# Layer 1's mixture of slots: dispatch weights normalised by slot before they are turned, and a new order on four engines

### What does this kernel compute?

```python
xn = rms_norm(x, gamma_x)
se = rms_norm(slot_embeds, gamma_slot)
logits = jnp.einsum('bsd,etd->bset', xn, se)
dispatch = jax.nn.softmax(logits, axis=1)          # over the tokens of a sequence
slots = jnp.einsum('bsd,bset->betd', xn, dispatch)
h = jax.nn.gelu(slots @ w1, approximate=False)
processed = h @ w2
combine = jax.nn.softmax(logits.reshape(b, s, e * t), axis=-1)   # over the slots
out = jnp.einsum('bnd,bsn->bsd', processed.reshape(b, e * t, d), combine)
```

### Which lines change?

- The logits are copied to SBUF negated, with their minimum by slot. ScalarE makes the exponentials there, slots in the partitions, and adds them up by slot in the same instructions.
- VectorE divides them by these sums. The shares are turned by TensorE, and ScalarE copies them to SBUF as the dispatch weights.
- The product of xn and the shares has slots as columns, so that the slots need neither division nor turn. The column of ones in xn, slots_n and its turns, slot_peak, slot_shift and their product go away.
- The peak by token comes from the minimum over the four chunks of slots (chunk_peak), turned into bank 7, the mix's; before it was a reduction over the 512 turned logits of each token.
- The copy of processed moves from VectorE to ScalarE.
- All four engines get a new order within the step.

```diff
-        xn = bufs("xn", [P, NT, N129])
+        xn = bufs("xn", [P, NT, D])
-        peak_turned = banks[:, 5, 0:P // 2].bitcast(BF16)
-        token_turned = banks[:, 1, 0:P // 2].bitcast(BF16)
+        peak_turned = banks[:, 7, 0:T // 2].bitcast(BF16)
+        token_turned = banks[:, 7, T // 2:T // 2 + P // 2].bitcast(BF16)
...
 TensorE: what goes
-                        for s in range(SC):
-                            last = pe.transpose(banks[:, 6, s * P:(s + 1) * P], slots_n[ub][:, s, :], ident)
...
-                        pe.transpose(peak_turned[0:SC, :], slot_peak[uf][:, :], ident_bf[:, :]
...
-                        for j in range(NT):
-                            last = pe.matmul(banks[:, 4 + j, :], ones_bf[0:SC, :],
-                                             slot_shift[uf][:, :, :].rearrange("c s p -> c (s p)"),
-                                             start=False, stop=True, skip_group_check=True)
...
-                            dst = banks[:, 4 + s // 2, P + (s % 2) * N129:P + (s % 2 + 1) * N129]
-                            for j in range(NT):
-                                last = pe.matmul(dst, dispatch[uf][:, j, s * P:(s + 1) * P], xn[uf][:, j, :],
-                                                 start=(j == 0), stop=(j == NT - 1))
...
 TensorE: what comes, and the order of a full step
+                    def turn_chunk_peak():
+                        pe.wait_ge(S["chunk_peak_ready"][uf], nf * 2 + uf + 1)
+                        if b:
+                            pe.wait_ge(S["gelu_ready"][ub], nb * HC + HC)
+                        for j in range(NT):
+                            last = pe.transpose(peak_turned[:, j * P:(j + 1) * P],
+                                                chunk_peak[uf][:, j * P:(j + 1) * P], ident_bf[:, :])
+                        last.then_inc(S["chunk_peak_turned"][uf], 1)
+                    def turn_shares(half):
+                        pe.wait_ge(S["shares_ready"][uf], nf * 2 + half + 1)
+                        if b:
+                            pe.wait_ge(S["slots_cols_ready"][ub], nb + 1)
+                            pe.wait_ge(S["dispatch_ready"][ub], nb * NT + NT)
+                        for j in range(NT):
+                            for s in (2 * half, 2 * half + 1):
+                                last = pe.transpose(banks[:, 4 + j, s * P:(s + 1) * P],
+                                                    slot_exps[uf][:, s, j * P:(j + 1) * P], ident)
+                    def make_slots():
+                        pe.wait_ge(S["dispatch_ready"][uf], nf * NT + NT)
+                        for j in range(NT):
+                            last = pe.matmul(banks[:, 4, :], xn[uf][:, j, :], dispatch[uf][:, j, :],
+                                             start=(j == 0), stop=(j == NT - 1))
+                        last.then_inc(S["slots_ready"][uf], 1)
...
+                        queries_keys_values()
+                        turn_xn()
+                        hidden(0)
+                        hidden(1)
+                        slot_logits(0)
+                        slot_logits(1)
+                        hidden(2)
+                        hidden(3)
+                        keys_times_values()
+                        turn_queries()
+                        process(0)
+                        attention()
+                        process(1)
+                        turn_chunk_peak()
+                        process(2)
+                        turn_token_peak()
+                        process(3)
+                        turn_attention()
+                        turn_shares(0)
+                        shift_logits()
+                        attention_out()
+                        turn_shares(1)
+                        mix()
+                        turn_xb()
+                        make_slots()
...
 ScalarE
+                    def slot_exponentials(s):
+                        act.wait_ge(S["minus_logits_ready"][uf], (nf * 2 + uf) * SC + s + 1)
+                        act.activation(slot_exps[uf][:, s, :], minus_logits[uf][:, s, :], ACT.Exp,
+                                       scale=-1.0, bias=minus_top[uf][:, s:s + 1], accum_out=slot_sums[uf][:, s:s + 1]
+                                       ).then_inc(S["slot_exps_ready"][uf], 1)
+                    def dispatch_rows(j):
+                        act.wait_ge(S["shares_turned"][uf], nf * 2 + uf + 1)
+                        act.activation(dispatch[uf][:, j, :], banks[:, 4 + j, :], ACT.Copy
+                                       ).then_inc(S["dispatch_ready"][uf], 1)
+                    def slot_columns():
+                        act.wait_ge(S["slots_ready"][uf], nf + 1)
+                        act.activation(slots_cols[uf][:, :], banks[:, 4, :], ACT.Identity, scale=gx_col[:, 0:1]
+                                       ).then_inc(S["slots_cols_ready"][uf], 1)
...
 VectorE
+                    def negate(s):
+                        dve.wait_ge(S["by_slot_ready"][uf], nf * 2 + s // 2 + 1)
+                        dve.tensor_scalar(minus_logits[uf][:, s, :], by_slot(s), -1.0, 3e38, ALU.mult, ALU.min,
+                                          accum_out=minus_top[uf][:, s:s + 1]).then_inc(S["minus_logits_ready"][uf], 1)
+                    def pair_chunks():
+                        cf.step(dve.tensor_tensor(chunk_pair[uf][:, :, :], minus_logits[uf][:, 0:2, :],
+                                                  minus_logits[uf][:, 2:4, :], ALU.min))
+                    def normalise_shares(half, inverted):
+                        chunks = slice(2 * half, 2 * half + 2)
+                        cf.wait(inverted)
+                        dve.tensor_tensor(slot_exps[uf][:, chunks, :], slot_exps[uf][:, chunks, :],
+                                          slot_inv[uf][:, chunks].unsqueeze(2).to_broadcast([P, 2, T]), ALU.mult
+                                          ).then_inc(S["shares_ready"][uf], 1)
+                    def token_peaks():
+                        dve.tensor_reduce(token_peak[uf][:, :], peak_turned.rearrange("p (j s) -> p j s", j=NT),
+                                          AX, ALU.min).then_inc(S["token_peak_ready"][uf], 1)
```

More of the change, by code:

```diff
@@ L1557, in keep_busy, with turn_xn, queries_keys_values @@
                             for _ in range(times):
[L1558 to L1575, removed]
+                                pe.matmul(banks[:, 6, :], ident, slot_cols[:, :], start=True, stop=True)
+                    def turn_xn():
                         pe.wait_ge(S["xn_ready"][uf], nf * NT + NT)
[L1577 to L1580, removed]
+                        turn(banks[:, 5, :], xn, uf, "xn_turned")
+                    def queries_keys_values():
                         pe.wait_ge(S["xb_cols_ready"][ua], na + 1)
@@ L1595, in step, with hidden, turn_queries @@
                             pe.wait_ge(S["combine_ready"][ub], nb + 1)
-                        for s in range(SC):
+                        for s in (2 * half, 2 * half + 1):
                             last = pe.matmul(by_slot(s), slot_cols[:, s * P:(s + 1) * P], xn_cols[uf][:, :],
                                              start=(s % 2 == 0), stop=False, skip_group_check=True)
[L1600 to L1608, removed]
-                        pe.transpose(peak_turned[0:SC, :], slot_peak[uf][:, :], ident_bf[:, :]
[L1610 to L1614, removed]
+                        last.then_inc(S["by_slot_ready"][uf], 1)
+                    def hidden(c):
+                        if c == 0:
+                            pe.wait_ge(S["slots_cols_ready"][ub], nb + 1)
+                        if c == 1:
+                            pe.wait_ge(mix_read, nb * 2 + ub + 1)
+                        if c >= 2:
+                            pe.wait_ge(S["gelu_ready"][ub], nb * HC + c - 1)
+                        pe.matmul(banks[:, 6 + c % 2, :], ffn_w1[:, c * P:(c + 1) * P], slots_cols[ub][:, :],
+                                  start=True, stop=True).then_inc(S["hid_ready"][ub], 1)
+                    def turn_queries():
                         pe.wait_ge(S["q_rows_ready"][ua], na * NT + NT)
@@ L1633, in step, with turn_attention, attention_out @@
                         last.then_inc(S["att_ready"][ua], 1)
-                    if f:
-                        pe.wait_ge(S["slot_shift_ready"][uf], nf * 2 + uf + 1)
-                        pe.wait_ge(S["slot_logits_ready"][uf], nf * SC + SC)
-                        for j in range(NT):
[L1638 to L1648, removed]
+                    def turn_attention():
                         pe.wait_ge(S["att_rows_ready"][ua], na * 2 + ua + 1)
                         turn(banks[:, 0, :], att, ua, "att_turned")
[L1651 to L1654, removed]
+                    def attention_out():
                         pe.wait_ge(S["att_cols_ready"][ua], na * 2 + ua + 1)
@@ L1668, in step, with turn_xb @@
[L1668 to L1679, removed]
```

(212 more changed lines are left out.)

247 lines of the change are left out of this document (126 added, 121 removed).

### What does the profiler show before the change?

One profiled execution on the slowest core, in us unless ns is written; L12 is line 12 of the kernel. 1 busy time (PEld: TensorE's weight loads), 2 busy tenths in 40 slices (PEclk: granted clock), 3 DMA queues, 4 the chain that ended last, 5 costly groups with the idle time before them and its releaser, 6 DMA issues.

```text
span 693.1 us, 14723 instructions
## 1 busy us (share of the span) xinstructions
PE 615.5 (89%) x3979; PEld 498.6 (72%) x3980; DVE 468.3 (68%) x1567; ACT 361.7 (52%) x803; POOL 268.1 (39%) x546
## 2 busy tenths in 40 slices
PE   4489999888762999999787999999999999999995
PEld 3377788776652999999445777778777777787773
DVE  4799998999533555455246677777787777777642
ACT  3479887898541544444013554554455545554452
POOL 1334766677564121210334333433344334432201
PEclk9699999999785999999999999999999999999998
DMA  5181122111014877775100000000000000000000
GB/s 148 33 244 47 54 65 72 53 53 55 31 61 155 253 232 231 236 235 174 28 8 8 9 17 17 9 8 15 15 15 15 15 15 8 12 12 9 9 8 16
DMA packets 39170, 46.73 MB, mean 67 GB/s; under 512 B 5152, under 2 KB 30816, under 8 KB 39136
## 3 DMA queue, kind: packets, MB, share of 16 engines
q1 hardware_dynamic: 35232, 39.24, 18.6%
q0 software_dynamic: 3328, 6.82, 3.4%
q10 hardware_dynamic: 576, 0.26, 0.1%
HBM read 34.58 MB, written 7.80 MB: 61 GB/s over the span
## 4 chain that ended last, share of the span: by engine, by line
PE 39%; DVE 8%; issue 2%; POOL 1%; ACT 0%; DMA 0%; DVEq 0%; POOLq 0%; ACTq 0%
PE banks L1564 8%; PE banks L1570 5%; PE banks L1699 5%; PE banks L1686 4%; PE banks L1598 4%; PE banks L1584 3%; DVE token_peak L1945 2%; PE banks L1546 2%; PE banks L1630 1%; PE banks L1664 1%; PE banks L1692 1%; DVE moments_e L1853 1%; PE banks L1620 1%; PE banks L1590 1%; DVE summed_e L1938 1%
## 5 line engine op out<-in xcount | busy, mean ns | idle before, releaser
L463 PE MATMUL banks<-xg_cols,w 128*128 128x128 f32 x624 | 77.3, 278 | 0.3 <-ACT xg_cols L497 0.3
L490 ACT ACTIVATE gate<-banks,b_cols 128x128 f32<-128x128 f32 x156 | 44.6, 368 | 57.6 <-PE banks L463 57.6
L463 PEld LDWEIGHTS banks<-xg_cols,w 128*128 128x128 f32 x624 | 74.0, 195 | 0.6 <-issue 0.6
L522 DVE SCALAR_TENSOR_TENSOR hidden<-banks,b_cols,gate 128x128 f32<-128x128 f32 x156 | 44.0, 344 | 43.0 <-ACT gate L490 42.8
L1570 PE MATMUL banks<-ffn_w,act_cols 128*128 128x128 f32 x512 | 66.2, 278 | 0.7 <-ACT act_cols L1721 0.7
L1570 PEld LDWEIGHTS banks<-ffn_w,act_cols 128*128 128x128 f32 x512 | 60.6, 192 | 7.9 <-issue 6.4
L1564 PE MATMUL banks<-slots_cols,ffn_w 128*128 128x512 f32 x128 | 64.1, 606 | 0.8 <-ACT slots_cols L1736 0.8
L1721 ACT ACTIVATE act_cols<-banks 128x512 f32<-128x512 f32 x64 | 38.2, 597 | 28.6 <-PE banks L1564 28.6
L548 POOL DMA_DIRECT2D xg<-sorted_x x40 | 21.9, 547 | 79.1 <-PE banks L472 58.6
L1787 POOL TENSOR_TENSOR rstd_b<-mean_var_b,eps 128x2 f32<-128x2 f32 x16 | 3.1, 197 | 105.4 <-DVE mean_var_b L1856 105.4
L453 PE MATMUL banks<-w,hidden 128*128 x312 | 41.3, 275 | 0.5 <-DVE hidden L522 0.5
(11 more groups left out here) (249 smaller groups left out, 1538.7 us busy)
## 6 DMA issues: line engine op xcount, KB each, us to landing
w<-w_dram SPq DMA_DIRECT2D x39, 512.0 KB, 4.6
xg<-sorted_x POOLq DMA_DIRECT2D x40, 64.0 KB, 4.0
sorted_y<-y_rows SPq DMA_DIRECT2D x39, 64.0 KB, 3.7
x_in_rows<-x_dram SPq DMA_DIRECT2D x16, 128.0 KB, 2.1
x_res<-x_dram SPq DMA_DIRECT2D x16, 128.0 KB, 2.2
xa<-normed SPq DMA_DIRECT2D x16, 128.0 KB, 2.1
out_dram<-final SPq DMA_DIRECT2D x16, 128.0 KB, 1.8
stage<-normed SPq DMA_DIRECT2D x14, 128.0 KB, 2.1
```

The lines of the kernel that those rows point to most:

```text
L463: last = pe.matmul(bank(u, k, c * P, (c + 1) * P), w1[parity][u][:, lo:lo + P], xg_cols[u][:, :], start=True, stop=True)
L490: act.activation(gate[u][:, c, :], bank(u, 2, c * P, (c + 1) * P), ACT.Sigmoid, bias=b1_cols[:, bass.ds(e1 * GC + XC + c, 1)]).then_inc(ga ...
L522: last = dve.scalar_tensor_tensor(hidden[u][:, c, :], bank(u, 1, c * P, (c + 1) * P), b1_cols[:, bass.ds(e1 * GC + c, 1)], gate[u][:, c, : ...
```

### What were the times without the change?

| what | value |
|---|---|
| time, median of three runs | 693.49 us (692.81 to 694.52) |
| profiled execution: its time, its span | 694.78 us, 693.1 us |
| TensorE matmul (PE), busy | 615.5 us, 89% of the span |
| VectorE (DVE), busy | 468.3 us, 68% |
| ScalarE (ACT), busy | 361.7 us, 52% |
| GpSimd (POOL), busy | 268.1 us, 39% |
| mean granted TensorE clock | 0.958 of full speed |

### What happened to the run time?

New time over old: 0.968, so faster.

The changed kernel takes 671.3 us (median of four runs, 669.74 to 672.46) against 693.39 us (692.81 to 694.52): ratio 0.968, 95% interval 0.966 to 0.970. It is 22.1 us faster; the forecast was 677.

The account below looks back on a forecast made before the run. TensorE was taken to set the steady state's time; 0.53 + 0.2 + 0.44 - 0.1, about 1.05 us a step, gave 17 us over 16 sequences, plus perhaps 1 us of drain, less possible waits: 677 us forecast, range 669 to 687.

Parts of the forecast that it names:

- the wait for token_peak: TensorE, ahead of the shift product by slot: a wait of 0.17 to 0.22 us goes away, counted as 0.2 us a step.
- That TensorE bounds the step, so that removed work counts in full: Layer 1's steady state: TensorE busy 213.1 of 215 us, so work leaving its queue counts fully unless a new wait appears.
- The terms of the sum, 1.05 us a step: TensorE's queue in each step: 0.53 + 0.2 + 0.44 - 0.1, about 1.05 us less, 17 us over 16 sequences.
- the shift product by slot: TensorE: this two-instruction product is removed, saving 0.53 us a step until the next group starts.
- the four turns of slots_n: TensorE: these turns are removed, saving 0.44 us a step; the eight turns by token stay.
- Streams 2 x 512 columns instead of 8 x 129, about as many: Slots product on TensorE: the new form streams about as many columns, so no gain was counted.
- One small bf16 turn is added, 0.1 us: TensorE: one added turn costs an estimated 0.1 us a step, taken off the gain.
- A wait of 0.1 to 0.4 us a step would eat a third: New order, tight at the chunk peaks and behind the gelus: such a TensorE wait would eat a third of the gain.
- ScalarE's load: ScalarE gains four exponentials and the copy of processed, about 2.6 us, lifting its 10.2 us a step to 12.8.
- VectorE's at 14.6: VectorE loses and gains operations, roughly even at 14.6 us a step.
- About 1 us was forecast for the drain: End of the kernel: the step without slots_n shortens the drain a little, perhaps 1 us.

### Why was the prediction right, and too small?

**The cause.** The change is faster because work left TensorE's queue, which sets the step, the time from one sequence to the next in the steady state. With the shift product (of zeros), four more turns and the old form of the slots product put back into the changed kernel, in its new order, the step went from 18.19 to 19.38 us, against 19.70 before the change: 1.19 of 1.51 us. The time went from 671.3 to 691.5 us, against 693.2: 20.2 of 21.9 us. That larger share holds a lower granted clock: the ten runs with the work put back range from 688.1 us (mean clock 0.960) to 693.7 (0.949), and by the fastest runs 18.4 of 21.3 us came back. Singly, the shift product cost 0.68, the turns 0.44 and the old form 0.07 us a step, and together their sum, 1.19. Of the 0.32 us a step that are left, the wait for token_peak behind attention_out has 0.28 in the trace of before.

**That TensorE bounds the step, so that removed work counts in full: right.** Over twelve steps TensorE was busy 233.75 of 236.37 us before, and all of 218.28 us after, and what was put back singly cost at least its own time (0.68 us a step for 0.53, 0.44 for 0.44).

**The terms of the sum, 1.05 us a step; measured 1.51.** The forecast added 0.53 us for the shift product by slot, 0.2 for a wait, 0.44 for the four turns of slots_n, and took off 0.1 for an added turn. The shift product was taken as 0.53 us; by itself it is that, but putting it back cost 0.68: the f32 turns of att ahead of it took 0.10 us longer, the turns of the shares behind it 0.06. The turns of slots_n were taken as 0.44, and that is what four turns cost. The wait for token_peak was taken as 0.2 and was 0.28 from start to start.

**"Streams 2 x 512 columns instead of 8 x 129, about as many": right for the form, and the largest term that was mis-sized.** The forecast gave the slots product no gain; it went from 1.98 to 1.72 us a step. Yet the old form in the changed kernel, between f32 groups, took 1.79 us, so the form is worth 0.07 us, which no timing could tell from nothing. The other 0.19 us go with the place in the queue: the old group stood between two bf16 products. In TensorE's timeline before:

```profile
555.44 0.22 PE L1680 MATMUL banks<-ident_bf,token_peak 128*2 128x128 bf16 x1
555.58 2.05 PE L1686 MATMUL banks<-xn,dispatch 128*128 128x129 f32 x16
557.57 0.61 PE L1692 MATMUL banks<-token_shift,ones_bf 2*128 2x256 bf16 x4
```

The 16 instructions of this group start 0.11 us apart, but the second starts 0.21 us behind the first, and token_shift's product 0.21 us behind the last, though the weights that the group waits for and the shift that this product waits for had been ready for over 1 us. These two edges are the 0.19 us.

The 0.07 us agree with a rule of the Trainium skill ("TensorE: Matmul & The Clock Gate", section "Back-to-back issue gap"), by which a single isolated product at the full clock takes its columns / 2.4 ns and some 2.5 ns more: with two passes for each recorded f32 instruction, an estimate gives 32 x 55.8 = 1.79 us for the short form and 8 x 215.8 = 1.73 for the long one; the traces show 1.79 and 1.72. The two passes are read from this case: an f32 instruction of 128 columns takes 1.79 / 16 = 0.11 us, a bf16 one (a turn of chunk_peak) 0.055. What that section of the Trainium skill gives for a sustained stream, 81 ns for 128 columns and 131 ns for 512, doesn't show here: 1.79 us / 32 = 56 ns and 1.72 us / 8 = 215 ns.

**"One small bf16 turn is added, 0.1 us": wrong in sign.** Two turns of chunk_peak took 0.11 us, and the one of slot_peak that they replaced had taken 0.15; the forecast did not subtract it. Nor did it count the neighbours. Before, the turn of slot_peak stood among the hidden chunks:

```profile
563.67 1.88 PE L1564 MATMUL banks<-slots_cols,ffn_w 128*128 128x512 f32 x4
565.48 0.22 PE L1609 MATMUL banks<-ident_bf,slot_peak 128*4 128x128 bf16 x1
565.63 1.12 PE L1564 MATMUL banks<-slots_cols,ffn_w 128*128 128x512 f32 x2
```

From start to start the four instructions ahead of it took 1.81 us and the two behind it 0.96; after the change four such instructions take 1.72 us. That is 0.2 us a step, most of what the hidden chunks lost (3.70 to 3.44 us).

**"A wait of 0.1 to 0.4 us a step would eat a third": it came, about 0.3 us, and the terms above outweighed it.** The prediction called the new order tight at the chunk peaks and behind the gelus. TensorE's own waits name none after the change, but a weight load that starts late delays the product behind it. In the changed kernel, on VectorE, ScalarE and TensorE's weight loads:

```profile
532.18 0.60 DVE L2013 TENSOR_SCALAR q_rows<-banks,qk_rms 128x128 f32<-128x128 f32 x2
532.83 0.52 PEld L1604 LDWEIGHTS banks<-v_rows,k_rows 128*128 128x128 f32 x4 [0.66 <-DVE q_rows L2013]
533.04 0.60 ACT L1763 ACTIVATE act_cols<-banks 128x512 f32<-128x512 f32 x1 [0.26 <-PE banks L1590]
533.69 0.97 PEld L1638 LDWEIGHTS banks<-ffn_w,act_cols 128*128 128x128 f32 x8 [0.17 <-ACT act_cols L1763]
```

Each load starts 0.05 us behind the end of what it waits for. Keys times values, which begins with the first load, went from 0.45 us before to 0.54, the turns of the queries ahead of the second load from 0.22 to 0.31, and the first chunk of process takes 1.00 us against 0.89 for the second: 0.29 us a step together. The chunk peaks are ready 0.5 us or more ahead of their turn. Process grew from 3.68 to 3.92 us; the wait for the gelu is 0.10 of this, and the rest stands beside the two bf16 turns among its chunks.

**The total.** The terms add up to 1.07 us and fell short by 0.44 us a step: 0.26 for the slots product, 0.14 for the small turn, 0.08 for the wait at token_peak, less 0.04 for all groups that it took as unchanged. That these came out even is luck: hidden chunks, mix and the turns of xb lost 0.45 us, and process, keys times values and the turns of the queries and of the weights gained 0.53, with other small shifts beside them. The forecast of 677 us also took about 1.5 us off the gain for waits. Without these 1.5 us and with 0.44 us more for each of 16 sequences it would have been 668.5 us; the 2.8 us to the measured 671.3 lie outside the steady steps, in the fill, the drain and the start of layer 1 (1.3 us later in the profiled execution), and were not told apart. ScalarE's load was forecast at 12.8 us a step and was 12.6; VectorE's at 14.6 and was 13.4.

**Fill and drain.** About 1 us was forecast for the drain. Behind the start of the last attention_out 42.72 us became 38.96, but attention_out had moved: it starts 8.06 us ahead of the end of TensorE's list for a step before (551.93 to 559.99 us) and 4.71 after (521.46 to 526.17), which is 3.35 of the 3.76 us. Fill and drain together went from 81.59 to 78.84 us. In the fill, between 370 and 375 us, behind waits of 0.56, 0.43, 0.52 and 0.72 us for ScalarE and VectorE, the granted clock was 0.57 in the profiled execution of the changed kernel, against 1.00 in the same stretch before the change (where 0.69 came at 380 to 385 us). This differs between executions: with the shift product put back four runs took 684.2, 684.5, 679.4 and 685.7 us with mean granted clocks of 0.954, 0.954, 0.961 and 0.949. In the profiled one (684.2 us) the clock was 0.51, 0.50 and 0.62 over the 15 us from 370 on, and the first step behind took 21.28 us against 18.39 in the changed kernel, 2.2 us more than the added work. What sets the clock there was not tried.

**What the order did.** An order of VectorE that removed only the wait from the kernel before left the time where it was (693.4 against 694.5 us, within the measurement's uncertainty): 0.28 us a step left in one place, 0.25 us came back in others. What the new order achieves is that the longer chain of exponentials, sums, division, turns and copies makes no longer waits than these 0.3 us a step. How much the old order would have cost with the new computation wasn't tried.

### What carries over to other kernels?

When one engine is busy over the whole step and its waits are a few per cent, price a change by what leaves that engine's queue, from start to start, and look at the neighbours of what leaves: the shift product's own 0.53 us missed a fifth of the 0.68 that it cost. Where recorded lengths overlap, look for short waits in the weight loads too. An order that removes one wait is worth little if the work behind it moves too. A product with the same columns in fewer, longer pieces gained only 4% of its group here.

### What was not expected of the hardware?

- An f32 group beside some bf16 products loses about 0.1 us at that edge, with nothing left to wait for: with the shift product put behind it the turn of att went from 0.22 to 0.31 us. The type alone doesn't do it. The products that show this have only 2 or 4 rows or columns in their loaded operand (slot_shift, token_shift, the turns of token_peak and slot_peak); ahead of the bf16 turns of chunk_peak, with 128 by 128, a chunk of process takes 0.89 us, as its eight instructions take between f32 groups, and only 0.05 us shows behind them. Shape and type weren't tried apart.
- Steps in which TensorE waits only for the two late weight loads repeat to 0.01 us (18.19 us, thirteen times in a row), while those of the kernel before ran between 19.56 and 19.88.
- The granted clock of the fill differs between executions, of one kernel too: over 370 to 385 us it was 0.57, 0.75 and 1.00 in the profiled execution of the changed kernel, 0.51, 0.50 and 0.62 with the shift product put back, and 0.77, 0.89 and 1.00 with more work still. Four runs with the shift product put back span 6.3 us, the slower the lower their mean clock (0.961 to 0.949).
